# A graph layer with residual and layer norm: VectorE's operations interleaved by chunk and half in every step

## What was changed

On VectorE the order of every step is new: the reciprocal is parted from the operation that needs it, and C, Y, statistics and aggregates of one half from each other, by operations of another chunk or half. Mean and variance are taken by halves, half 1 of chunk i-2 first, and `mean_var` counts two a chunk. In the third stage the leaky ReLU of the aggregate moves behind the statistics. No operation is added or taken away, and the programs of the other engines keep their order; ScalarE's `std_of` waits for both halves.

```diff
             def std_of(c):
-                act.wait_ge(mean_var, c + 1)
+                act.wait_ge(mean_var, 2 * c + 2)
...
                 if h == 0 and c >= 2:
-                    dve.wait_ge(mean_var, c - 1)
+                    dve.wait_ge(mean_var, 2 * c - 2)
...
-            def mean_var_of(c):
+            def mean_var_half(c, h):
                 if c >= NLN:
                     dve.wait_ge(rstd, c - NLN + 1)
-                dve.wait_ge(stats, c * 2 + 2)
-                for r in range(R):
+                dve.wait_ge(stats, c * 2 + h + 1)
+                for r in range(h * HR, (h + 1) * HR):
                     last = dve.bn_aggr(MV[:, c % NLN, r, :], ST[:, c % 2, r, :])
                 last.then_inc(mean_var, 1)
 
-            def rstd_of(c):
+            def recip_of(c):
                 dve.wait_ge(std, c + 1)
...
+            def rstd_of(c):
                 dve.wait_ge(recip, c + 1)
...
                 if 0 <= i - 3 < C:
+                    recip_of(i - 3)
+                if 0 <= i - 2 < C:
+                    c2_half(i - 2, 1)
+                if 0 <= i - 1 < C:
+                    h1_half(i - 1, 1)
+                if 0 <= i - 3 < C:
                     rstd_of(i - 3)
                 if 0 <= i - 2 < C:
-                    c2_half(i - 2, 1)
                     y_half(i - 2, 1)
-                    stats_half(i - 2, 1)
-                    mean_var_of(i - 2)
-                if 0 <= i - 1 < C:
-                    h1_half(i - 1, 1)
                 if edges:
                     counts(e, 0)
                     scan1(e)
                 if 0 <= i - 3 < C:
                     normalise(i - 3)
+                if 0 <= i - 2 < C:
+                    stats_half(i - 2, 1)
                 if 0 <= i - 1 < C:
                     c2_half(i - 1, 0)
+                if 0 <= i - 2 < C:
+                    mean_var_half(i - 2, 1)
+                if 0 <= i - 1 < C:
                     y_half(i - 1, 0)
+                if 0 <= i - 2 < C:
+                    mean_var_half(i - 2, 0)
+                if edges and e + 1 < G:
+                    reach(e + 1)
+                if 0 <= i - 1 < C:
                     stats_half(i - 1, 0)
                 if edges:
-                    if e + 1 < G:
-                        reach(e + 1)
                     counts(e, 1)
...
+                if 0 <= u - 3 < G:
+                    recip_e_of(u - 3)
+                if 0 <= u - 2 < G:
+                    leaky_e(u - 2)
                 if 0 <= u + 1 < G:
                     add_agg(u + 1)
                 if 0 <= u - 3 < G:
-                    recip_e_of(u - 3)
-                if 0 <= u + 1 < G:
-                    leaky_agg(u + 1)
-                if 0 <= u - 3 < G:
                     rstd_e_of(u - 3)
                 if 0 <= u - 2 < G:
-                    leaky_e(u - 2)
+                    sum_e(u - 2)
                 if 0 <= u < G:
                     scan2(u)
                 if 0 <= u - 2 < G:
-                    sum_e(u - 2)
                     stats_e_of(u - 2)
+                if 0 <= u + 1 < G:
+                    leaky_agg(u + 1)
+                if 0 <= u - 2 < G:
                     mean_var_e_of(u - 2)
```

## What the kernel has to compute

```python
def _egnn_conv(x, src, dst, edge_attr, W_msg, W_edge, W_root, b):
    msg = x[src] @ W_msg + edge_attr @ W_edge
    agg = jax.ops.segment_max(msg, dst, num_segments=x.shape[0])
    agg = jnp.where(jnp.isneginf(agg), 0.0, agg)
    return agg + x @ W_root + b
c1 = jax.nn.leaky_relu(_egnn_conv(X, src, dst, edge_attr, W1_msg, W1_edge, W1_root, b1))
c2 = jax.nn.leaky_relu(_egnn_conv(c1, src, dst, edge_attr, W2_msg, W2_edge, W2_root, b2))
...
x = _layernorm(x + c2)
```

## Baseline

| | |
|---|---|
| median of three runs | 1044.31 us (1042.74 to 1047.2) |
| profiled execution, its own time | 1043.93 us |
| span of its trace | 1042.2 us |
| TensorE busy | 902.3 us (87%) |
| VectorE busy | 927.3 us (89%) |
| ScalarE busy | 781.7 us (75%) |
| GpSimd busy | 766.4 us (74%) |
| chain that ended last, by engine | PE 40%, DVE 27%, issue 10%, DMA 9%, POOL 8%, ACT 4% |

### Profiler output for the unedited kernel

How to read it: one execution, slowest core, us unless ns; L and a number is a source line. 1 busy time by engine, 2 the same in 40 slices (tenths; PEclk the granted TensorE clock), 3 DMA queues, 4 the chain that set the end, 5 groups by cost and what they waited for, 6 DMA issues and landing times.

```text
span 1042.2 us, 22599 instructions
## 1 busy us (share of the span) xinstructions
PE 902.3 (87%) x5835; PEld 649.5 (62%) x5835; DVE 927.3 (89%) x3440; ACT 781.7 (75%) x2114; POOL 766.4 (74%) x793
## 2 busy tenths in 40 slices
PE   4799999999999999999899999999778887787850
PEld 2466666666666666666567667667567676676640
DVE  6899999999999999999899999999889998999970
ACT  3589999999999999998688888888645555555550
POOL 7777777777777777777777776777647777777775
PEclk9899999999999999999899999999989999999985
DMA  8578889989988988987577776776876667767720
GB/s 211 132 201 258 258 236 246 265 231 253 261 226 257 260 231 248 255 230 226 157 234 211 209 224 198 215 220 200 265 205 226 210 203 203 216 204 202 202 95 27
DMA packets 118256, 224.38 MB, mean 215 GB/s; under 512 B 25906, under 2 KB 46002, under 8 KB 118130
## 3 DMA queue, kind: packets, MB, share of 16 engines
q1 hardware_dynamic: 93042, 184.37, 59.5%
q0 software_dynamic: 25088, 38.59, 14.5%
HBM read 135.85 MB, written 87.00 MB: 214 GB/s over the span
## 4 chain that ended last, share of the span: by engine, by line
PE 40%; DVE 27%; issue 10%; DMA 9%; POOL 8%; ACT 4%; SPq 1%; DVEq 0%; ACTq 0%; POOLq 0%
PE p_c L524 8%; PE p_h L496 7%; DMA HD<-z_dst 5%; DVE ST L879 5%; DVE SC L927 4%; POOL YE L435 3%; DVE C L863 3%; POOL XG L435 3%; PE p_dst L579 3%; DVE Y L871 3%; PE p_msg L553 3%; DMA XA<-agg_src 3%; PE p_src L557 3%; PE p_x L504 3%; DVE MV L887 2%
## 5 line engine op out<-in xcount | busy, mean ns | idle before, releaser
L715 ACT ACTIVATE YN<-Y,NM,RS 128x96 f32<-128x96 f32 x686 | 265.5, 460 | 14.0 <-DVE NM L896 14.0
L435 POOL DMA_INDIRECT XG<-table,aggi x196 | 191.8, 979 | 79.1 <-issue 55.7
L475 POOL DMA_INDIRECT out_rows<-YE,outi x196 | 197.3, 1006 | 67.1 <-issue 57.6
L435 POOL DMA_INDIRECT XG<-in_xrows,srci x196 | 187.7, 958 | 60.1 <-issue 59.4
L435 POOL DMA_INDIRECT YE<-in_xrows,dsti x196 | 187.9, 959 | 59.7 <-issue 58.5
L496 PE MATMUL p_h<-XT,wr 128*96 128x512 f32 x306 | 158.4, 599 | 0.8 <-issue 0.8
L879 DVE BATCH_NORM_STATS2 ST<-Y 128x6 f32<-128x96 f32 x784 | 145.3, 247 | 13.6
L524 PEld LDWEIGHTS p_c<-wr,H 128*128 128x128 f32 x880 | 112.3, 194 | 60.3 <-DVE C L863 34.3
L524 PE MATMUL p_c<-wr,H 128*128 128x96 f32 x880 | 120.5, 281 | 16.2 <-DVE C L863 16.2
L927 DVE TENSOR_TENSOR_SCAN SC<-RUN,SC,p_msg 96x512 f32<-96x512 f32 x96 | 121.6, 1267 | 0.5 <-PE p_msg L594 0.5
L762 ACT ACTIVATE HDR<-HD 96x512 f32<-96x512 f32 x49 | 30.8, 629 | 99.9 <-DMA HD<-z_dst 99.9
(11 more groups left out here) (145 smaller groups left out, 2128.3 us busy)
## 6 DMA issues: line engine op xcount, KB each, us to landing
XT<-in_xcols SPq DMA_DIRECT2D x98, 384.0 KB
out_rows<-YN SPq DMA_DIRECT2D x98, 384.0 KB
RUN<-same_run SPq DMA_DIRECT2D x98, 192.0 KB, 4.6
SB<-in_src_flat SPq DMA_DIRECT2D x49, 256.0 KB
root_src<-RT SPq DMA_DIRECT2D x49, 192.0 KB
table<-ROW SPq DMA_DIRECT2D x49, 192.0 KB
z_dst<-HD SPq DMA_DIRECT2D x49, 192.0 KB
agg_src<-XG SPq DMA_DIRECT2D x49, 192.0 KB, 4.0
```

Of the source, the lines that this page charges most:

```text
L435: pool.indirect_dma_start(out=to, out_offset=None, in_=rows, in_offset=bass.IndirectOffsetOnAxis(ap=idx, axis=0))\
L475: pool.indirect_dma_start(out=out, out_offset=bass.IndirectOffsetOnAxis(ap=outi[:, t:t + 1], axis=0), in_=YE[:, t, :], in_offset=None).the ...
L715: last = act.activation(YN[:, c % NYN, r, :], Y[:, c % NY, r, :], ACT.Identity, bias=NM[:, c % NLN, r:r + 1], scale=RS[:, c % NLN, r:r + 1])
```

## Timing with the edit

Run time went down by 0.52%.

The changed kernel took 1039.07 us, the median of nine runs (1035.73 to 1043.56), against 1045.48 us of the kernel before in the same runs: the ratio is 0.9948, with a 95% interval of 0.993 to 0.9966, so it is about half a per cent faster. The profiled execution took 1037.99 us.

The account below looks back on a forecast made before the run. GpSimd's transfers were taken as the bound, so only an earlier first scatter pays; the dense step, held by waiting on ScalarE, gains 0.05 to 0.1 us, 2 to 4 us in all: 1040 us, range 1029 to 1047.

Parts of the forecast that it names:

- The step: Second stage, 525 to 738 us: VectorE's 5.59 us step, run about 38 times, gains only 0.05 to 0.1 us.
- this ring: Second stage: NM, ScalarE's four rows and C, VectorE's way back to NM take 5.4 us, with handovers some 5.5.
- The sum: Whole kernel: 0.05 to 0.1 us a dense step makes 2 to 4 us, through an earlier first scatter.
- The first stage: Before the table gathers at 500.0 us: can bring them forward by less than GpSimd's 2.11 us wait.
- The last stage: First scatter at 773.2 us to the end: 269 us of GpSimd scatters that no other engine shortens.
- The slower one: Second stage: Sqrt waits for a late aggregate, 0.2 us more a step, about 1050 us; slower given 0.11.
- The faster one: Second stage: ScalarE keeps ahead, step falls to TensorE's 5.1 us, time about 1025; over 0.5% faster given 0.38.
- An operation and the one that needs it: VectorE: a dependent op starts some 0.04 us after its predecessor ends, an independent one 0.09 before.

## Afterwards

### Why the prediction was right

**The step.** The prediction read from the program that minus mean times the reciprocal, NM, now stands behind C and H in VectorE's order, while ScalarE can normalise the first four rows, and then write C, only when NM is there, and VectorE needs that C in the same step. It added this ring up to about 5.5 us. The step of the second stage measured 5.53 us, against 5.59 before. Read from start to start round the ring it is 0.19 us from NM to ScalarE's four rows, 1.45 to ScalarE's C, 0.49 to VectorE's C and 3.40 to the next NM; the prediction had 0.17, 1.43, 0.47 and 3.34, and about 0.1 of handovers. This ring is the main cause of the small gain: the same operations occupy VectorE for about 4.9 us of a step (141.13 busy of 160 us, times 5.53), and 0.63 us a step went into a wait for ScalarE's C that was not there before. It is shown by moving NM alone: one place earlier, ahead of H, the step fell to 5.01 us and the kernel to 1020.65 us; one place later, behind Y, it rose to 5.99 us and 1059.73 us. The changed kernel took 1039.07.

**The sum.** The gain was to be 2 to 4 us in all, 0.05 to 0.1 us in each of some 38 steps, all of it through an earlier first scatter. Over 36 steps of the second stage the mean went from 5.62 to 5.54 us, which is 2.9 us; that term was sized well. The measured gain is about 5.4 us by the ratio (0.52% of 1045) and 6.4 us between the medians, more than the sum. The two traces show where the 6.0 us between their spans come from. The first scatter starts 2.10 us earlier: 2.93 from those 36 steps, 0.31 from the five ahead of them and 0.83 from the four that are mixed with the third stage, less 1.52 by which these steps begin later and 0.45 by which the way from the last reciprocal to the scatter grew. The other 3.9 us fall behind the first scatter, in a stretch that the prediction held to be fixed. So the step was foreseen, but it is in part luck that the total came out within 1 us of the forecast 1040: the later start and the shorter last stage, both put wrongly, went opposite ways. With the dense part reordered alone the first scatter came 5.4 us earlier, of which 2.8 lie in the 36 steps, 1.2 in the five ahead of them and 2.0 in the mixed ones, less 0.4 by which these steps begin later and 0.2 from the last reciprocal to the scatter. That kernel took 1037.54 us, not to be told from the 1039.07 of the whole change. The prediction gave 0.51 to a change within half a per cent and 0.38 to a larger gain; the measured one, 0.34 to 0.70%, lies on that border.

**GpSimd's two stages.** The first stage was to start the table gathers earlier by less than 2.11 us. That was wrong: they start 1.5 us later, at 501.5, since GpSimd's gathers of that stage took 3.2 us more (378.8 us busy against 375.6), and only 1.7 us of that could come out of the wait ahead of the table gathers (0.42 us instead of 2.11). The last stage was held to be scatters that no other engine shortens. It did get shorter, 265.1 against 269.0 us, because behind the first scatter GpSimd waits for normalised rows 0.3 us instead of 4.9. With the third stage reordered alone the last stage was shorter by 3.8 us as well, but the first scatter then started 3.8 us later and the kernel took 1044.15 us against 1043.43: by itself that part of the change brings nothing, as the prediction's sum had it, though not for the reason it gave.

**The other sides.** The slower one was a ring 0.2 us longer than added up, through Sqrt, which waits for both halves' aggregates. Sqrt did become tight: in one step of the trace the last aggregate ends at 642.54 and Sqrt starts at 642.57, while ScalarE's rows ahead of it end at 642.59, so it costs at most a tenth of a microsecond. The faster one, that ScalarE keeps ahead and the step falls to TensorE's 5.1 us and the time to about 1025, is what the kernel does once NM stands one place earlier: 5.01 us and 1020.65 us.

**An operation and the one that needs it.** The prediction took 0.04 us of gap for an operation that needs the one ahead of it and 0.09 of overlap for one that does not. In the changed kernel Y, which does not need NM, starts 0.08 us before NM's end, and YN 0.08 before Y's; with NM moved one place later YN stood right behind the NM that it needs and started 0.04 us after its end. VectorE's whole busy time is 51 us less for the same 3440 operations. The Trainium skill, in VectorE: DVE Perf Modes, section "The DRAIN you can't avoid", says that after each operation the next does not start until the pipeline is empty, that semaphores between eight chained copies cost nothing extra, and, pointing to another section, that an operation which is not held starts earlier. The trace agrees with the last: 0.04 us behind or 0.08 ahead makes parting a pair worth about 0.1 us here, so for this mix of operations the first statement does not hold, and waiting for the operation just ahead is not free.

### What to carry to other kernels

When an in-order engine is reordered to hide its own latencies, follow the rings through the other engines' programs first: from the result that another engine waits for, through that engine, to the operation that waits for it in turn, and on to the same result of the next step; if that way is longer than the work of every engine, its length is the step, and every engine on it has idle time. The result that another engine waits for goes early; here one operation between the reciprocal and NM was enough, and whether none would do as well was not tried. Moving a single 0.16 us operation ahead of a 0.6 us one was worth 18 us here, about three times the whole reordering.

### What the runs showed that was not expected

GpSimd's indirect gathers of targets took a little longer wherever the dense part was reordered, those of sources in two of these four kernels (one trace each). The means of those of the first stage, sources and targets, are 958 and 959 ns in the kernel before and 958 and 958 with the third stage reordered alone; they are 963 and 969 in the changed kernel, 958 and 964 with the dense order alone, 965 and 969 with NM earlier and 959 and 967 with NM later. That is 1 to 3 us over the 392 gathers of that stage, which GpSimd fills. The medians are the same (944 ns); a few gathers became long, from 60 us on the longest took 1.43 to 1.49 us, against 1.25 to 1.26 with the dense part in its old order. Whether VectorE's denser order or the order of transfers slows them was not tried.

The order of the third stage moved time from one place to another: on the kernel before, 3.8 us later at the first scatter and 3.8 us fewer behind it; on top of the new dense order, 3.3 us later and 2.9 fewer. On top of the new dense order its mixed steps took 32.2 us against 31.0. Why they take longer was not taken apart.
